# Two matrix products that share their left operand, computed by one level of Strassen's scheme

## The diff under test

The first two products share x. They are taken as one product of x with the 1,024 columns of emb and linear_w.T side by side, cut in halves three ways (k, batch, columns), and computed with seven half-size products in place of eight, with sums and differences of halves as operands. Each of the seven (B, C, D, A, E, F, G in the order run) is four steps of two k-tiles, 24 matmuls a step, on one of two sets of four PSUM banks. x is resident in SBUF in float32, no longer in split form: it is split anew for each product, into a ring of three slots that holds both operands' parts. Weight blocks are loaded again for each product. VectorE makes the sums and differences, one step ahead of the splitting; ScalarE makes all leading parts; partial results leave PSUM after each product, or stay there to be added to. The squares use the same ring. The loops over tiles are written out.

The diff, cut to its core:

```diff
+PB, PC, PD, PA, PE_, PF, PG = range(7)
+STEPS = 4
+SL_STEPS = 7 * STEPS
+X_HALVES = {A12: (1, 0), A21: (0, 1), A11: (0, 0), A22: (1, 1)}     # (half of k, half of the batch)
+W_BLOCKS = {PB: [(1, 0)], PC: [(0, 1), (0, 0)], PD: [(1, 1)], PA: [(0, 0)], PE_: [(1, 1)],
+            PF: [(1, 1), (0, 1)], PG: [(1, 0)]}
+BANK_SET = {PB: 0, PC: 1, PD: 1, PA: 0, PE_: 0, PF: 0, PG: 0}
+FRESH = (PB, PC, PA)
+RING = 3
...
 # SyncE
+            def load_w(n):
+                if n >= RING + 1:
+                    sp.wait_ge(w_lo_ready, n - RING)
+                elif n == RING:
+                    sp.wait_ge(w0_lo_ready, 2)
+                i, j = divmod(n, STEPS)
+                for op, (kh, nh) in enumerate(W_BLOCKS[i]):
+                    k = kh * 8 + 2 * j
+                    for src, c0 in ((emb, 0), (linT, NH)):
+                        sp.dma_start(w_part(n, op)[:, :, c0:c0 + NH],
+                                     src[k:k + 2, :, nh * NH:(nh + 1) * NH].rearrange("a p n -> p a n")
+                                     ).then_inc(w_loaded[n % RING], 16)
...
+            for n in range(1, SL_STEPS):
+                i, j = divmod(n, STEPS)
+                if i == PB:
+                    load_x(A12, j)
+                if i == PC:
+                    load_x(A21, j)
+                    load_x(A22, j)
+                if i == PD:
+                    load_x(A11, j)
+                load_w(n)
...
 # TensorE
-            use_tile(EMB, ...)        # 16 k-tiles
-            use_tile(LIN, ...)        # 16 k-tiles
+            for n in range(1, SL_STEPS):
+                i, j = divmod(n, STEPS)
+                pe.wait_ge(w_hi_ready, n)
+                pe.wait_ge(x_hi_ready, n)
+                pe.wait_ge(x_lo_ready, n)
+                pe.wait_ge(w_lo_ready, n)
+                for d in range(DT):
+                    if j == 0 and i in (PD, PA):
+                        pe.wait_ge(act_evicted, acts(PC if i == PD else PB) - DT + d + 1)
+                    if j == 0 and i in (PE_, PF, PG):
+                        pe.wait_ge(dve_evicted, dves(i - 1) - DT + d + 1)
+                    for t in range(2):
+                        mm = three(BANK_SET[i] * DT + d, slot(n) + t, d, slot(n) + t,
+                                   start=i in FRESH and j == 0 and t == 0,
+                                   stop=j == STEPS - 1 and t == 1,
+                                   skip=i in (PD, PE_, PF, PG))
...
 # ScalarE
+            def leading(n):
+                i, j = divmod(n, STEPS)
...
+                elif n > RING:
+                    eng.wait_ge(step_done, n - RING + 1)
+                if i in (PC, PE_, PF, PG):
+                    eng.wait_ge(w_combined, w_combinings(n))
+                else:
+                    eng.wait_ge(w_loaded[n % RING], w_landed(n))
+                nc.scalar.copy(sta_hi[:, slot(n):slot(n) + 2, :], w_source(n)).then_inc(w_hi_ready, 1)
...
+                nc.scalar.copy(mov_hi[:, slot(n):slot(n) + 2, :], x_source(n)).then_inc(x_hi_ready, 1)
...
 # VectorE
+            def combine_x(n):
+                i, j = divmod(n, STEPS)
+                if i == PC:
+                    dve.wait_ge(x_loaded[A21][j], 16)
+                    dve.wait_ge(x_loaded[A22][j], 16)
+                    nc.vector.tensor_tensor(sig_part(j), x_part(A21, j), x_part(A22, j), ALU.add
+                                            ).then_inc(x_combined, 1)
...
+            def combine_w(n):
...
+                dve.wait_ge(w_loaded[n % RING], w_landed(n))
...
+                nc.vector.tensor_tensor(out, a, b, ALU.subtract).then_inc(w_combined, 1)
+            def rest(n, w_src, x_src, w_tiles=2):
+                dve.wait_ge(w_hi_ready, n)
+                hi = sta_hi[:, slot(n):slot(n) + w_tiles, :].bitcast(F32)
+                nc.vector.tensor_tensor(sta_lo[:, slot(n):slot(n) + w_tiles, :], w_src, hi, ALU.subtract
+                                        ).then_inc(w_lo_ready, 1)
+                dve.wait_ge(x_hi_ready, n)
+                nc.vector.tensor_tensor(mov_lo[:, slot(n):slot(n) + 2, :], x_src,
+                                        mov_hi[:, slot(n):slot(n) + 2, :].bitcast(F32), ALU.subtract
+                                        ).then_inc(x_lo_ready, 1)
...
+            for n in range(1, SL_STEPS + KT):
+                if n + 1 < SL_STEPS:
+                    combine_w(n + 1)
+                    combine_x(n + 1)
+                if n < SL_STEPS:
+                    rest(n, w_source(n), x_source(n))
...
+                i, j = divmod(n - 2, STEPS)
+                if j == STEPS - 1 and i in (PA, PE_, PF):
+                    evict(i)
```

More of the change, by code:

```diff
@@ L73, in build @@
-        lin = sb("lin", [P, BANKS, NB])
-        b_sb = sb("b_sb", [P, 3, DT])
-        zeros = sb("zeros", [P, NB], mybir.dt.bfloat16)
-        psum = ctx.enter_context(nc.psum_tensor("psum", [P, BANKS, NB], F32))
-        sta_loaded = [sem(f"sta_loaded{i}") for i in range(2)]
-        mov_loaded = [sem(f"mov_loaded{i}") for i in range(2)]
+        RING_AT, X_AT, SIG_AT, WRAW_AT, TAU_AT, S_AT, LIN_AT = 0, 48, 112, 128, 152, 168, 184
+        base = (nc.sbuf_base + 31) // 32 * 32
+        ctx.enter_context(nc.sbuf_tensor("arena", [P, 200 * 256], F32))
@@ new lines, in build @@
+        u_hi = at("u_hi", [P, BANKS, NB], TAU_AT, F32R)
+        u_lo = at("u_lo", [P, BANKS, NB], X_AT, F32R)
+        h_hi = at("h_hi", [P, BANKS, NB], RING_AT, F32R)
+        h_lo = at("h_lo", [P, BANKS, NB], RING_AT + 16, F32R)
+        psum = ctx.enter_context(nc.psum_tensor("psum", [P, BANKS, NB], F32))
+        x0_loaded = [sem(f"x0_loaded{t}") for t in range(2)]
+        e0_loaded = sem("e0_loaded")
+        l0_loaded = sem("l0_loaded")
+        w0_loaded = sem("w0_loaded")
+        x0_hi_ready = sem("x0_hi_ready")
@@ L81, in build @@
+        w0_hi_ready = sem("w0_hi_ready")
+        x0_lo_ready = sem("x0_lo_ready")
+        w0_lo_ready = sem("w0_lo_ready")
+        zeros_ready = sem("zeros_ready")
+        x_loaded = [[sem(f"x_loaded{q}{j}") for j in range(STEPS)] for q in range(4)]
+        w_loaded = [sem(f"w_loaded{i}") for i in range(RING)]
+        xq_loaded = [sem(f"xq_loaded{i}") for i in range(4)]
+        eq_loaded = [sem(f"eq_loaded{i}") for i in range(4)]
         w1_loaded = sem("w1_loaded")
@@ L122, in build, with slot, w_landed, x_part @@
         stored = sem("stored")
[L124 to L130, removed]
+        def slot(n):
+            return n % RING * 2
+        def w_landed(n):
+            return sum(32 * len(W_BLOCKS[m // STEPS]) for m in range(1, n + 1) if m % RING == n % RING)
+        def x_part(q, j):
+            return x[:, q * 8 + 2 * j:q * 8 + 2 * j + 2, :]
+        def sig_part(j):
+            return sig[:, 2 * j:2 * j + 2, :]
+        def tau_part(j):
+            return tau[:, 2 * j:2 * j + 2, :]
+        def w_part(n, op):
+            at_ = n % RING * 4 + op * 2
+            return w_raw[:, at_:at_ + 2, :]
+        def x_source(n):
+            i, j = divmod(n, STEPS)
+            if i in (PC, PE_):
+                return sig_part(j)
+            return x_part({PB: A12, PD: A12, PA: A11, PF: A11, PG: A22}[i], j)
+        def w_source(n):
+            i, j = divmod(n, STEPS)
+            return tau_part(j) if i in (PC, PE_) else w_part(n, 0)
+        def x_combinings(n):
+            return sum(m // STEPS in (PC, PD, PF) for m in range(n + 1))
+        def w_combinings(n):
+            return sum(m // STEPS in (PC, PE_, PF, PG) for m in range(n + 1))
+        def xq_raw(k):
+            return x[:, k % 4 * 2:k % 4 * 2 + 2, :]
+        def xq_sq(k):
+            return x[:, 8 + k % 4 * 2:8 + k % 4 * 2 + 2, :]
+        def eq_raw(k):
+            return sig[:, k % 4, :]
+        def eq_sq(k):
+            return sig[:, 4 + k % 4, :]
+        def acts(i):
+            return sum(4 for p in (PB, PC, PD, PG) if p <= i)
+        def dves(i):
+            return sum(4 for p in (PA, PE_, PF) if p <= i)
         block = ctx.enter_context(nc.Block())
@@ L150, in _ @@
[L150 to L173, removed]
@@ L176, in _ @@
+            for k in range(4):
+                load_q(k)
+            sp.wait_ge(w_lo_ready, SL_STEPS - 1)
+            sp.dma_start(w_raw[:, 0:DT, :], w1T.rearrange("t p n -> p t n")).then_inc(w1_loaded, 16)
+            sp.dma_start(w_raw[:, DT:2 * DT, :], w2T.rearrange("t p n -> p t n")).then_inc(w2_loaded, 16)
+            for k in range(4, KT):
+                load_q(k)
             for n, (j, c0, c1) in enumerate(RESULTS):
@@ L184, in _, with product, three @@
         def _(pe):
[L185 to L207, removed]
+            def product(bank, sta, st, d, mov, mt, start=False, stop=False, skip=False):
+                return nc.tensor.matmul(psum[:, bank, :], sta[:, st, d * P:(d + 1) * P], mov[:, mt, :],
+                                        start=start, stop=stop, skip_group_check=skip)
+            def three(bank, st, d, mt, start=False, stop=False, skip=False):
```

(237 more changed lines are left out.)

267 lines of the change are left out of this document (102 added, 165 removed).

## What the kernel has to compute

```python
B, N, D, O = 1024, 2048, 512, 512            # x is (1024, 2048), float32
sum_emb = x @ emb                            # product 1, (1024, 512)
sum_sq  = (x * x) @ (emb * emb)              # product 3, (1024, 512)
interaction = 0.5 * (sum_emb * sum_emb - sum_sq)
h = relu(interaction @ mlp1_w.T + mlp1_b)
interaction_out = h @ mlp2_w.T + mlp2_b
linear_out = x @ linear_w.T + linear_b       # product 2, (1024, 512)
return linear_out + interaction_out
```

## Where the time went without the edit

| | before |
|---|---|
| device time, median of 3 (lowest, highest) | 315.38 us (315.37, 315.51) |
| the profiled execution: span of its records | 313.5 us |
| TensorE busy, matmuls | 309.0 us (99%), 1,363 |
| VectorE busy, instructions | 112.7 us (36%), 142 |
| ScalarE busy, instructions | 92.9 us (30%), 131 |
| HBM read | 31.46 MB, mean 107 GB/s with the writes |
| chain that ended last | TensorE 98%, DMA 1% |
| granted TensorE clock | 9 of 9 tenths in every slice |

### Profiler output for the unedited kernel

How to read it: one execution, slowest core, us unless ns; L and a number is a source line. 1 busy time by engine, 2 the same in 40 slices (tenths; PEclk the granted TensorE clock), 3 DMA queues, 4 the chain that set the end, 5 groups by cost and what they waited for, 6 DMA issues and landing times.

```text
span 313.5 us, 4233 instructions
## 1 busy us (share of the span) xinstructions
PE 309.0 (99%) x1363; PEld 254.3 (81%) x1363; DVE 112.7 (36%) x142; ACT 92.9 (30%) x131; POOL 0.2 (0%) x4
## 2 busy tenths in 40 slices
PE   7999999999999999999999999999999999999996
PEld 4888888888888888888888888888888888888885
DVE  3735353544401010101012754343323538722322
ACT  2010100101061110101013464655646644744000
POOL 0000000000000000000000000000000000000000
PEclk9999999999999999999999999999999999999999
DMA  6744545344212112121245344535434330000122
GB/s 207 229 166 130 164 120 169 121 152 149 67 33 54 49 39 62 33 67 33 67 149 205 114 170 135 167 134 163 138 132 142 128 134 0 2 0 0 67 102 100
DMA packets 14311, 33.66 MB, mean 107 GB/s; under 512 B 1632, under 2 KB 2144, under 8 KB 14304
## 3 DMA queue, kind: packets, MB, share of 16 engines
q1 hardware_dynamic: 14160, 33.44, 34.1%
q10 hardware_dynamic: 144, 0.13, 0.1%
HBM read 31.46 MB, written 2.10 MB: 107 GB/s over the span
## 4 chain that ended last, share of the span: by engine, by line
PE 98%; DMA 1%; DVE 0%; issue 0%
PE psum L186 84%; PE psum L281 14%; DMA mov_raw<-xT 1%; DVE lin L496 0%; DVE mov_hi L421 0%; DVE sta_hi L423 0%
## 5 line engine op out<-in xcount | busy, mean ns | idle before, releaser
L186 PE MATMUL psum<-mov_hi,sta_hi 128*128 (+1 forms) x384 | 149.1, 392 | 0.5 <-DVE sta_hi L423 0.5
L186 PE MATMUL psum<-mov_lo,sta_hi 128*128 (+1 forms) x384 | 148.2, 389 | 0.0
L186 PE MATMUL psum<-mov_hi,sta_lo 128*128 (+1 forms) x384 | 119.1, 389 | 0.0
L186 PEld LDWEIGHTS psum<-mov_hi,sta_hi 128*128 128x128 f32 x384 | 72.5, 189 | 16.6 <-DVE sta_hi L423 1.4
L186 PEld LDWEIGHTS psum<-mov_hi,sta_lo 128*128 128x128 f32 x384 | 72.1, 188 | 15.1
L186 PEld LDWEIGHTS psum<-mov_lo,sta_hi 128*128 128x128 f32 x384 | 72.0, 188 | 14.9
L398 DVE TENSOR_TENSOR sta_lo<-sta_raw,sta_hi 128x512 fp32r<-128x512 f32 x32 | 22.2, 692 | 112.3 <-ACT sta_hi L316 112.3
L316 ACT CAST sta_hi<-sta_raw 128x512 fp32r<-128x512 f32 x31 | 19.3, 623 | 140.0 <-PE psum L186 137.8
L415 DVE TENSOR_TENSOR mov_lo<-mov_sq,mov_hi 128x1024 f32 (+1 forms) x16 | 19.6, 1224 | 17.1 <-ACT mov_hi L325 17.1
L281 PE MATMUL psum<-mov_lo,mov_hi 128*128 (+2 forms) x68 | 25.6, 377 | 0.0
L281 PE MATMUL psum<-mov_hi,mov_lo 128*128 (+2 forms) x68 | 25.6, 376 | 0.0
(11 more groups left out here) (26 smaller groups left out, 68.4 us busy)
## 6 DMA issues: line engine op xcount, KB each, us to landing
mov_raw<-xT SPq DMA_DIRECT2D x31, 512.0 KB, 3.9
sta_raw<-emb SPq DMA_DIRECT2D x31, 256.0 KB, 2.6
sta_raw<-linT SPq DMA_DIRECT2D x16, 256.0 KB, 2.6
outT<-lin SPq DMA_DIRECT2D x7, 256.0 KB, 2.0
w_raw<-w1T SPq DMA_DIRECT2D x1, 1024.0 KB, 5.3
w_raw<-w2T SPq DMA_DIRECT2D x1, 1024.0 KB, 5.4
mov_raw<-xT SPq DMA_DIRECT2D x2, 256.0 KB, 3.4
outT<-lin SPq DMA_DIRECT2D x2, 128.0 KB, 1.9
```

The lines of the kernel that those rows point to most:

```text
L186: return nc.tensor.matmul(psum[:, bank, :], sta[:, slot, d * P:(d + 1) * P], mov[:, bass.ds(at, 1), :].rearrange("p a n -> p (a n)"), star ...
```

## On the chip

The edit saved 5.0% of the run time.

| | before | after |
|---|---|---|
| device time, median of 4 runs | 315.38 us | 299.64 us (299.33 to 300.03) |
| ratio, with its 95% interval | | 0.950 [0.949, 0.951] |
| span of the profiled execution | 313.5 us | 297.6 us |
| TensorE busy, matmuls | 309.0 us, 1,363 | 289.0 us, 1,267 |
| VectorE / ScalarE busy | 112.7 / 92.9 us | 166.3 / 136.9 us |

The account below looks back on a forecast made before the run. TensorE was taken to set the end, so the number of matmuls and any new wait count: 315.4 - 21.6 (matmuls) + 8.5 (8 load wait, 0.5 bank changes) = 302.3 us. Predicted 302.5 us, range 296.5 to 309 us.

Parts of the forecast that it names:

- 21.6 us for matmuls: Seven products hold 672 matmuls where two products with x held 768; 96 fewer at 0.225 us save 21.6 us.
- 0.5 us for changes of banks: Between the seven products: seven changes of PSUM banks were charged 0.5 us in all.
- The forecast's 0.225 us: TensorE's time per matmul before the change: 178 matmuls fill 40.00 us, with no waits between them.
- The second term: Third step of C: waits for loads and VectorE until 46 us; TensorE unhindered there at about 38; 8 us charged.
- The forecast had 4.9 us: Before the third step of C: four VectorE passes of 1.22 us after the landing at 41 us, ending at 46.
- The forecast took 325 GB/s: Loads of B and C: fully busy queues move 325 GB/s, so all 12.6 MB have landed at 41 us.
- The fear that rows of 1 and 2 KB would hold the queues to 220 GB/s: B and C land at 60 us, the wait grows to some 27 us, time 321 us; slower was given 0.06.
- the third step of C at 38 us: Unhindered by loads, TensorE would reach the third step of C at about 38 us.
- VectorE stays just inside a step: In products C, D and F: VectorE needs 4.9 us of passes a step, against TensorE's 5.4 us.

## Afterwards

### Why the forecast of 302.5 us held, and which term was too large

The forecast was 302.5 us (296.5 to 309), from 315.4 us less 21.6 us for matmuls, plus 8 us of waiting for loads in C and 0.5 us for changes of banks; these add up to 302.3 us. Measured: 299.6 us.

The main cause of the gain is the number of matmuls. TensorE set the end before (99% busy), a matmul takes 0.227 us before and after, and 96 of them are worth 21.8 us. (The forecast's 0.225 us divides 40 us by all 178 matmuls that touch them, those at the two edges too.) This is shown, not only argued: with the 96 matmuls of one product run twice, so that there were as many as before, the kernel took 321.6 us, 21.9 us more than the change.

The second term, the wait for loads in C, had the right mechanism and the wrong size: 8 us were charged and 5.8 us were given back. From the former start, 11.11 us for the second tile, and five steps of 5.44 us the third step of C would begin at 38.3 us; it began at 44.1 us, 2.6 us of that for a later start and 3.2 us for waits. Of the 2.2 us charged too much, 1.9 us are the landing of C's last blocks, which came sooner than forecast.

- The chain is the one forecast: VectorE makes the sums and differences of a step ahead of splitting the step before, so the third step of C waits until C's last blocks have landed and four passes of VectorE behind that are done. In the three executions recorded with this order and all its loads (the change, products of zeros put into its first step, one product's matmuls run twice), the last weights of C were taken up at 39.20, 39.00 and 39.70 us, and the third step of C began 4.89 us later each time, at 44.09, 43.89 and 44.59 us. The forecast had 4.9 us. With one weight block a step less to load in C, and nothing else changed in the work, the kernel took 297.0 us. With each step split before the next one's sums and differences, but only up to the third step of C, it took 296.6 us.
- The queues were faster than supposed. The forecast took 325 GB/s, from 2.5 to 6 us of the trace before, when the loads had just begun; in the change the same stretch showed 260 GB/s, and 15 to 40 us, in B and C, 364 GB/s. C's last block landed at 39.2 us instead of 41, and the third step of C began at 44.1 us instead of 46. The fear that rows of 1 and 2 KB would hold the queues to 220 GB/s did not come true. The Trainium skill, in "DMA: Bandwidth & Descriptors", section Specifications, gives 512 B as the smallest transfer that runs at line rate; by that rule rows of 1 KB cost nothing, and this trace agrees, at 364 GB/s.
- Where the waits stood was forecast only in part. In the profiled execution of the change the last step of B waited 1.5 us and the second step of C 1.0 us, each for an earlier landing in the same way; the first and third steps of C followed with gaps of 0.2 us. With one product's matmuls run twice, the wait in C stood at the third step (1.1 us).
- TensorE would not have been at the third step of C at 38 us, but at 40.9 us. The forecast left the first step out: it needs 1 MB instead of 0.75 MB before its second half can run, TensorE waited 1.9 us in it, and in the profiled execution the granted clock was 0.50, its level of 1.2 GHz, from 7.3 to 10.7 us. The second step began 2.62 us later than the second tile did before. The omission did not spoil the sum, because the charge ran from 38 us to the time that the landing sets, and a later start falls inside that stretch. The forecast did not reason so, and here it was lucky. That the start does not count, the runs show for a difference of 0.4 us: with products of zeros in the first step the clock stayed whole, the second step began 0.4 us later still, and the kernel took 299.6 us, as without. What the whole 2.6 us would be worth ahead of that wait, no run shows.

The 0.5 us for changes of banks did not show: from the third step of C to the end of the squares, with every later change of product among them, 912 matmuls took 207.0 us, 0.227 us each.

That VectorE stays just inside a step, with 4.9 us of passes in 5.4 us, was right for the order as it is, but it leaves less room than the forecast said. With each step split before the next one's sums and differences, all through the first two products, the waits in B and C went, and the kernel still took 299.3 us: 1.5 us of waiting came back at the start of D, where ScalarE cleared C's banks late because it was waiting for VectorE, and 1.2 us at the start of F. The time is held from two sides, by the landing of C's blocks and by VectorE's unbroken run of passes after it. Only an order that serves both, splitting first up to the third step of C and combining first from there, gave about 3 us back (296.6 us).

What stays open is the rest of the give-back, in the first step: with that mixed order every later wait of TensorE was gone, and the second step still began at 14.0 us, where the second tile before began at 11.1. No run here loaded less for it or split it in another way, so its worth with the later waits gone was not measured by itself.

### What to carry to other kernels

When an engine is at its limit, take the saving from the count of its instructions, and then look only for stretches in which something else must be ready sooner than before: here the first 44 us, in which most of the operands are loaded for the first time. Losses ahead of a wait that the loads set need not add to it: here the wait in C took up a start that was 0.4 us later. So look at the last wait first, and measure there. And before an engine's program is reordered to lift a wait, follow who else waits in order for what is now made later: the eviction on another engine paid for it here.

### What was not expected of the hardware

- The queues moved 363 to 367 GB/s from 15 to 40 us, in all six executions that load everything, in loads of 256 and 512 KB with rows of 1 and 2 KB; the kernel before showed 325 GB/s from 2.5 to 6 us.
- VectorE's passes over 128x1024 have a duration of 1.22 us but follow one another every 1.14 us or so; four passes in a row are 4.6 us, not 4.9. The first matmul came 0.26 us behind the last of them, so the 4.9 us of the forecast held from landing to matmul.
- The granted clock fell to half at the wait in the first step in some executions and not in others, and the waits differed in length. It fell where TensorE had waited 1.9 us (0.57 from 7 to 11 us, in the change), 2.1 us (0.59, with the splitting first up to the third step of C only) and 1.7 us (0.63, with one product's matmuls run twice). It stayed whole, 1.00, where the wait was 1.3 us (splitting first all through) and 1.4 us (one weight block a step less to load in C). In the change the fall cost nothing that the times show, since C's landing set the later start.
